# Attention kernel: the VectorE transpose of the probabilities moved to the head of the even step, and the SyncE program in a loop

## The edit

The transpose of quad x-2 is issued on VectorE ahead of the maximum and subtraction of quad x-1, no longer behind them. The wait for the product before it (`valued`), which SyncE made before it issued the eight DMAs, is now made by VectorE before the transpose. SyncE's program for the whole attention, before written out for all 33 groups, is now the loop form `over_stages` that ScalarE, VectorE and GpSimd have already. The work done is the same.

```diff
@@ square
         dve.wait_ge(self.normed, n + 1)
         if real(before(g, w, 1)[0]):
             dve.wait_ge(self.landed, PLACING * n)
+            dve.wait_ge(self.valued, n)
         dve.transpose(self.squares(w).rearrange("p h n i -> p n h i"),
@@ place
         n = g * QUADS + w
         sp.wait_ge(self.squared, n + 1)
-        if real(before(g, w, 1)[0]):
-            sp.wait_ge(self.valued, n)
         for b in range(2):
@@ SyncE
-            for g in range(last + 1):
-                body(g, min(g // GROUPS, 1), g - min(g // GROUPS, 1) * GROUPS, g < last, g > 0)
+            over_stages(sp, body)
@@ VectorE
+                    if not late and two:
+                        sm.square(dve, *before(g, x, 2))
                     if not late and one:
                         sm.maximum(dve, *before(g, x, 1))
                         sm.shift(dve, *before(g, x, 1))
-                    if not late and two:
-                        sm.square(dve, *before(g, x, 2))
```

## The computation

```python
HEADS = 20; DHEAD = 64; SCALE = DHEAD ** (-0.5)

def _attention(x, ctx, wq, wk, wv, wo, bo):
    q = (x @ wq).reshape(B, N, HEADS, DHEAD).transpose(0, 2, 1, 3)
    k = (ctx @ wk).reshape(B, M, HEADS, DHEAD).transpose(0, 2, 1, 3)
    v = (ctx @ wv).reshape(B, M, HEADS, DHEAD).transpose(0, 2, 1, 3)
    sim = jnp.einsum('bhid,bhjd->bhij', q, k) * SCALE
    attn = jax.nn.softmax(sim, axis=-1)
    out = jnp.einsum('bhij,bhjd->bhid', attn, v)
    return out.transpose(0, 2, 1, 3).reshape(B, N, INNER) @ wo + bo

n = _layer_norm(x, ln1_g, ln1_b)
x = x + _attention(n, n, a1_wq, a1_wk, a1_wv, a1_wo, a1_bo)
n = _layer_norm(x, ln2_g, ln2_b)
x = x + _attention(n, context, a2_wq, a2_wk, a2_wv, a2_wo, a2_bo)
x = _geglu_ff(_layer_norm(x, ln3_g, ln3_b), ff_w1, ff_b1, ff_w2, ff_b2) + x
```

## Baseline

| | before |
|---|---|
| median of the runs | 2736.02 us |
| the profiled execution's own time | 2735.43 us |
| its span, instructions | 2733.5 us, 89300 |
| PE busy | 2584.9 us (95%) |
| DVE / ACT / POOL busy | 1584.7 / 1313.7 / 824.5 us |
| granted TensorE clock, mean | 0.982 |
| DVE maximum (L236), mean of one | 1222 ns, x160 |
| DVE subtraction (L243), mean of one | 1225 ns, x160 |
| ACT exponential (L264), mean of one | 1054 ns, x160 |
| DMAs of `place` (L295) | x1280, 64.0 KB each |

### One profiled run, no edit

The page is one execution under the profiler, slowest core; times in us unless marked ns, Lnnn a source line. Parts: engine busy times, 40 slices in busy tenths (PEclk is TensorE's granted clock), DMA queues, the critical chain, the costliest instruction groups (busy, mean ns, idle before and its releaser), DMA issues. The chain is left out here.

```text
span 2733.5 us, 89300 instructions
## 1 busy us (share of the span) xinstructions
PE 2584.9 (95%) x37888; PEld 2140.2 (78%) x37888; DVE 1584.7 (58%) x2449; ACT 1313.7 (48%) x2318; POOL 824.5 (30%) x584
## 2 busy tenths in 40 slices
PE   7989999899999999999999999999999999979999
PEld 5667777677787777877777888888888888867887
DVE  6887878665555555455556555454555555535554
ACT  6666666454445454445544444444444444422222
POOL 3433344323223222222222222223222222214443
PEclk9999999999999999999999999999999999989999
DMA  2222121332222222222233222222222222212221
GB/s 72 72 69 67 46 69 39 89 85 66 64 58 70 64 68 64 57 64 70 72 79 104 65 68 65 62 65 77 64 69 62 71 76 68 59 45 64 58 58 53
DMA packets 194350, 181.84 MB, mean 67 GB/s; under 512 B 25568, under 2 KB 153056, under 8 KB 194016
## 3 DMA queue, kind: packets, MB, share of 16 engines
q1 hardware_dynamic: 185376, 166.94, 23.6%
q10 hardware_dynamic: 8640, 9.70, 1.3%
HBM read 71.69 MB, written 20.97 MB: 34 GB/s over the span
## 5 line engine op out<-in xcount | busy, mean ns | idle before, releaser
L269 POOL TENSOR_TENSOR att_sm_e<-att_sm_e,att_sm_inverse 128x1024 f32<-128x1024 f32 x160 | 305.6, 1910 | 1406.9 <-DVE att_sm_inverse L260 1406.9
L623 ACT ACTIVATE att_keys<-att_sm_proj 128x512 f32<-128x512 f32 x320 | 191.8, 599 | 526.3 <-PE att_sm_proj L748 526.3
L814 PEld LDWEIGHTS att_sm_y<-att_wo,att_outs 128*128 128x128 f32 x2560 | 362.7, 191 | 19.8 <-issue 9.3
L814 PE MATMUL att_sm_y<-att_wo,att_outs 128*128 128x160 f32 x2560 | 371.9, 301 | 5.5 <-DVE ln_xo L474 4.8
L236 DVE TENSOR_REDUCE att_sm_top<-att_sm_scores 128x16 f32<-128x1024 f32 x160 | 195.6, 1222 | 248.5 <-PE att_sm_scores L783 248.0
L253 DVE TENSOR_REDUCE att_sm_total<-att_sm_e 128x16 f32<-128x1024 f32 x160 | 195.0, 1219 | 241.0 <-ACT att_sm_e L264 240.9
L631 ACT ACTIVATE att_values<-att_sm_proj 128x512 f32<-128x512 f32 x320 | 192.7, 602 | 223.3 <-PE att_sm_proj L767 222.6
L802 PEld LDWEIGHTS att_sm_out<-att_sm_placed,att_values 64*64 64x64 f32 x10240 | 169.2, 138 | 131.1 <-DMA att_sm_placed<-att_sm_e 89.2
L802 PE MATMUL att_sm_out<-att_sm_placed,att_values 64*64 64x64 f32 x10240 | 191.7, 225 | 72.4 <-DMA att_sm_placed<-att_sm_e 72.3
L644 ACT ACTIVATE att_outs<-att_sm_out 128x512 f32<-128x512 f32 x320 | 177.2, 597 | 170.9 <-PE att_sm_out L802 121.8
L616 ACT ACTIVATE att_queries<-att_sm_proj 128x512 f32<-128x512 f32 x320 | 190.3, 595 | 94.8 <-PE att_sm_proj L728 94.7
(11 more groups left out here) (175 smaller groups left out, 5536.3 us busy)
## 6 DMA issues: line engine op xcount, KB each, us to landing
att_sm_placed<-att_sm_e SPq DMA_DIRECT2D x1280, 64.0 KB, 2.0
x<-ln_xo SPq DMA_DIRECT2D x48, 320.0 KB, 2.7
ln_x<-x SPq DMA_DIRECT2D x48, 320.0 KB, 3.4
ln_xr<-x SPq DMA_DIRECT2D x48, 320.0 KB, 3.3
ip_c_x<-in_ctx SPq DMA_DIRECT2D x16, 512.0 KB, 5.0
att_c_x<-in_ctx SPq DMA_DIRECT2D x16, 512.0 KB, 5.2
ip_x<-in_x SPq DMA_DIRECT2D x16, 320.0 KB, 5.6
ln_xr<-in_x SPq DMA_DIRECT2D x16, 320.0 KB, 3.7
```

The source lines that it names most:

```text
L269: pool.tensor_tensor(e, e, self.inverse[:].rearrange("p r q -> p (r q)").unsqueeze(2).broadcast_to([P, 16, 64]), ALU.mult).then_inc(self.n ...
L623: act.activation(keys[s % RING][:], sm.proj[1][:], ACT.Copy).then_inc(k_in, 1)
L814: end = pe.matmul(sm.y[:, 0:DIM], outs[:, 2 * w + z, block], wo_sb[:, u, :], start=u == 0, stop=u == UNITS - 1)
```

## Measured

New time over old: 1.0205, so slower.

The changed kernel takes 2793.61 us (median of four runs, 2792.5 to 2796.5) against 2736.87 us (four runs, 2733.59 to 2743.88): a ratio of 1.0205, with a 95% interval of 1.0184 to 1.0227. It is 57 us slower. The forecast was 2761 us, between 2730 and 2788.

The account below looks back on a forecast made before the run. The prediction took TensorE, 95% busy, to bound the kernel. Self-attention 20 us plus cross-attention 17 us less 10 us from earlier squares made 27 us slower, rounded down to 25: 2761 us, between 2730 and 2788.

Parts of the forecast that it names:

- The mechanism: Behind the product: transpose, maximum, subtraction, exponential, queries' bank, done near 5.6 us; TensorE has 3.8 us other work in self-attention, 5.1 in cross-attention.
- quads beside the output projection have slack: Both attentions: quads worked beside the output projection can take the later chain without stalling TensorE; no cost was counted.
- The forecast for the two attentions: Self-attention loss 20 us plus cross-attention loss 17 us less 10 us gained on squares: 27 us slower.
- The sum for the self-attention: Stalls up to 1.8 us at two or three quads per group; 1.75 us DMA wait absorbs most, leaving about 20 us.
- a gain from earlier squares: Self-attention: landing some 0.3 us earlier, two such waits in each of 16 groups, gives back about 10 us.
- The forecast's net of 10 us: Self-attention: about 20 us lost to stalls, less about 10 us given back by earlier squares.
- The cross-attention's term: Cross-attention: no DMA wait absorbs the stalls; two quads at 0.5 us in 16 groups, about 17 us lost.
- The loop: SyncE's program as a loop: priced at nothing, since that queue is not the last one awaited.
- The strongest way to the other side: DMA waits absorb all stalls; earlier squares and shorter SyncE program take 1 us from 32 waits: about 2705 us; faster by over 0.5%: 0.16.

## Looking back

### Why the prediction was wrong in size and right in direction

**The main cause.** The changed kernel is slower because VectorE, at the head of the even step, waits for the end of TensorE's product with the values before it transposes, and so starts maximum and subtraction of the next quad only 1.4 us after the product has ended (931.57 against 930.15). With everything as in the change, but SyncE's program written out, it took 2.03% longer than before; with the new order and that one wait left on SyncE, it was 1.79% faster than before. The wait on VectorE makes the 3.8% between them, some 104 us. It costs that only together with the new order: with the wait on VectorE, but the transpose behind maximum and subtraction as before, the ratio was 1.0029. In the changed kernel VectorE stood idle ahead of its transposes for 548 us until the product's end.

**The mechanism was foreseen and holds.** The forecast said that transpose, maximum, subtraction, exponential and the emptying of the queries' bank would follow the product one behind the other, 5.6 us in all, where TensorE has 3.8 us of other work in the self-attention. The trace shows 5.43 us (product's end at 930.15, bank empty at 935.58) where it was 3.2 us before. TensorE's waits for that bank grew from 1.3 to 62.3 us. With the maximum alone moved back ahead of the transpose, they fell to 10.5 us and the kernel took as long as before (ratio 0.9990). That ScalarE's order passes the delay on is shown too: with VectorE left as changed and the exponential moved behind banks of the odd step, these waits were 0.5 us and the ratio fell from 1.0205 to 1.0094. The Trainium skill's page "PSUM — Partial Sum Buffer", section "Engine vs sequencer instructions", states that the queues of ScalarE, VectorE and GpSimd are strictly first in, first out; the trace agrees for ScalarE: the projection into the queries' bank had ended at 932.20, but its emptying started only at 935.00, behind an exponential that had waited 2.13 us for its input.

**The step that failed: "quads beside the output projection have slack".** By that the forecast put the cost of quads worked beside the output projection at nothing. But the delayed exponential also delays the sum and reciprocal, and the addition to the output stands behind these on VectorE. The output projection needs the bank that this addition empties. TensorE's waits for it grew from 4.8 to 32.6 us in 35 waits, about one per group. The forecast for the two attentions was 27 us; they became 53.1 us longer (35.4 and 17.7). This missing term of 27.8 us is about as large as the 26 us by which the forecast for the attentions fell short. Of the other 6.5 us up to the measured time, 4.2 us are scatter ahead of the attentions and 2 us came from rounding 27 down to 25.

**The sum for the self-attention had a second flaw, and two errors in it cancelled.** It said that the waits for the placed squares would take up most of the stalls, leaving 20 us, and then counted 10 us of the same waits once more as a gain from earlier squares. These waits fell there from 53.1 to 3.1 us, though the placing started no sooner behind the product than before (1.4 to 1.5 us, by medians of each step, against 1.2 to 1.7 us): they vanished under the new stalls. TensorE waited 60.6 us longer for the queries' bank (61.9 against 1.3); less those 50 us this is 10.6 us. The forecast's net of 10 us meets that by luck, since it let the stalls absorb too little and made up for it by the double count. With the 20.6 us that TensorE waited longer for the addition (22.5 against 1.9) it comes to 31 of the measured 35.4 us, which is as near as stretches that scatter by 7 us allow.

**The cross-attention's term had the right size, in part for other reasons.** Forecast were 17 us from two stalls of 0.5 us a group; it became 17.7 us longer. The weight loads waited 12.0 us for the queries' bank in 31 waits, so twice a group, 0.4 us each. The matmuls waited 7.2 us more for the addition (10.1 against 2.9 us) and 2.4 us less for squares.

**The loop was priced at nothing, and rightly.** With the loop and the moved wait but the old order, the ratio was 1.0029 (1.0007 to 1.0050), and undoing the loop alone in the changed kernel left the ratio at 1.0203 against 1.0205.

**The strongest way to the other side** was earlier squares that shorten the waits for them. The new order does give that, but only where VectorE doesn't wait for the product: then the waits fell from 72.3 to 25.4 us and both attentions were shorter, by 44.6 and 9.3 us. The forecast took the product wait and the order as one thing and didn't ask who needs the wait. The transpose doesn't need it, since it writes to a buffer that this product doesn't read; the DMAs behind it do, since they write the buffer that it reads.

Left open: whether the new order with the wait on SyncE keeps its gain when SyncE's program is a loop. That wasn't tried. Why the granted clock fell from 0.98 to 0.94 in the self-attention of the kernel with the exponential behind the keys' bank is open too.

### What to carry to other kernels

Put a wait on the instruction that needs it, not on the engine ahead of it: an engine with one in-order queue delays all that stands behind the wait, here maximum and subtraction that needed nothing of the product. When an operation is put ahead of others, follow each result behind it until an instruction of the bounding engine waits for it; here there were two such ends, the queries' bank and the output's bank, and the forecast followed one. When a new stall hides an old wait, that wait may be taken off the sum only once.

### What the runs showed of the hardware

Nothing of the chip itself was unexpected. One reading of the profile is worth knowing: in the cross-attention of the changed kernel the projections' waits for the queries' bank, 0.6 us at the longest, showed only in the rows of the weight loads (8.4 us in 16 waits), and nothing of them in the waits of the matmuls that follow. TensorE's busy time grew there by 9.5 us (1033.7 against 1024.2 us) with the work unchanged; that the waits went into it is likely, but not shown.
